# Cross-attention and feed-forward on one core: the last eight output blocks by seven block products instead of eight

### What is the reference?

```python
# x (2, 1024, 2048) f32, ctx (2, 2048, 2048) f32, weight (2048, 2048) f32, 64 centroids
def _L0_xattn_ref(x1, x2, ...):              # fake_quant: 8-bit rounding with scale and zero point
    return jnp.matmul(fake_quant(x1), fake_quant(x2))

def _L0_ffn_ref(input, weight, bias, centroids, assignments):
    x = input.reshape(-1, shape[-1])
    hits = _softmax(x @ centroids.T / 0.1) > 0.01
    query_sel, cluster_sel = jnp.any(hits, axis=1), jnp.any(hits, axis=0)
    row_sel = cluster_sel[assignments]
    dense = x @ weight.T + bias
    return jnp.where(query_sel[:, None] & row_sel[None, :], dense, 0)

x = x + _L0_xattn_ref(_layernorm(x), ctx_4096, ...)
x = x + _L0_ffn_ref(_layernorm(x), ...)
```

### What does the change do?

Output blocks 0 to 7 stay dense tiles. Blocks 8 to 15 are done in 8 rounds (first four for batch 1, then four for batch 0), each two output blocks by 1024 rows, with Strassen's form: 7 products of 128 outputs, 8 feature blocks and 512 rows, in place of 8. For that:

- 16 units of sums of the halves' rows (8 for each batch) are made by VectorE and ScalarE behind the tiles of output blocks 0 to 5 (`mix_unit`, `unit_high`), and each is stored to DRAM (1 MB).
- batch 1's sums are loaded over batch 0's halves near the end of the dense tiles; in the fourth round, the halves of batch 0 and its sums are loaded for the last four (`load_block`).
- y is stored to DRAM when it is made, and loaded tile by tile (`load_y`); VectorE no longer rebuilds it. The store of means and deviations goes.
- the weights of a round are loaded as four blocks, mixed in f32 and split (`mix_weights`, `part_high`, `part_low`); the products are added on VectorE (`add_product`).
- the tiles of blocks 6 and 7 are taken in halves: both blocks' batch 0 first, then batch 1.

```diff
-XN_SCALE = 1024.0
+XN_SCALE = 256.0
+        PRODUCTS = [(A11, "B", 0, 0), (S2, "T", 1, 0), (A12, "B", 1, 0), (S3, "T", 0, 1),
+                    (S1, "T", 0, 0), (A22, "T", 1, 1), (S4, "B", 1, 1)]
+        OP = 8
+        TILES = [(o, g) for o in range(OP - 2) for g in range(GA)]
+        TILES += [(o, g) for half in range(2) for o in range(OP - 2, OP) for g in range(GB * half, GB * half + GB)]
+        UNIT_AT = {n: u for u, n in enumerate([3] + [GA * o + g for o in range(1, OP - 2) for g in range(GA - 1)])}
 # SyncE
+            def keep_y(b, n, s):
...
+                sp.dma_start(y_d[b, n], XY[:, n, b * MB:(b + 1) * MB]).then_inc(kept[s], 16)
+            def load_y(n):
...
+                    wait(sp, stored[n % 2], 16 * (n // 2))
+                    sp.dma_start(out_sb[n % 2], y_d[b, o, :, c * G:(c + 1) * G]).then_inc(y_in[n % 2], 16)
+            def store(n):
...
+                sp.dma_start(out_t[o, :, at:at + G], out_sb[n % 2]).then_inc(stored[n % 2], 16)
+                load_y(n + 2)
+            def store_unit(u):
+                b, kk = unit_of(u)
+                wait(sp, t_saved, 16 * u)
+                wait(sp, t_step, 10 * (u + 1))
+                sp.dma_start(t_d[b, 2 * kk:2 * kk + 2].rearrange("e p m -> p e m"), mixed).then_inc(t_saved, 16)
+            for o in range(OP - 2):
+                if 2 <= o:
+                    load_w(o + 2, o % 2)
+                for n in range(GA * o, GA * o + GA):
+                    store(n)
+                    if n in UNIT_AT:
+                        store_unit(UNIT_AT[n])
+            def load_block(w, i):
+                if w != NW // 2 - 1:
+                    return
+                wait(sp, product_ready, products_of(w, i))
...
+                        sp.dma_start(dst, kept_at).then_inc(block_in[i], 16)   # four of 512 KB, rows of 1 KB
 # ScalarE
+            def unit_high(u):
+                wait(act, t_saved, 16 * u)
+                for e, (d, step) in enumerate(((d13, 1), (d24, 5))):
+                    act.wait_ge(t_step, 10 * u + step)
+                    act.activation(mixed[:, e, 0:MB], d, ACT.Copy).then_inc(t_high, 1)
 # VectorE
-            def rebuild_y(o, g):
...
+            def finish(n):
...
+                dve.tensor_tensor(t, t, q_bc[:, at:at + G], ALU.mult).then_inc(select_step, 1)
+                dve.wait_ge(y_in[n % 2], 16 * (n // 2 + 1))
+                dve.wait_ge(select_step, n + 1)
+                dve.tensor_tensor(u, u, t, ALU.add).then_inc(final_step, 1)
+            def mix_unit(u):
...
+                for l, out in ((0, d13), (1, e13)):
+                    at = (2 * b + l) * MB
+                    dve.tensor_tensor(out.rearrange("p (c m) -> p c m", c=2), rows[:, :, at + G:at + MB],
+                                      rows[:, 0, at:at + MB].rearrange("p (c m) -> p c m", c=2), ALU.subtract).then_inc(t_step, 1)
+                for l, mix13, mix24 in ((0, d13, d24), (1, e13, e24)):
...
+                    dve.tensor_tensor(mix24[:, 0:G], half(l, 1, 1), mix13[:, 0:G], ALU.subtract).then_inc(t_step, 1)
...
+                    dve.tensor_tensor(mix24[:, G:MB], half(l, 1, 0), mix24[:, 0:G], ALU.subtract).then_inc(t_step, 1)
+                for e, d in enumerate((d13, d24)):
+                    dve.wait_ge(t_high, 2 * u + e + 1)
+                    dve.tensor_tensor(mixed[:, e, MB:2 * MB], d, mixed[:, e, 0:MB], ALU.subtract).then_inc(t_step, 1)
+                for e, l in enumerate((e13, e24)):
...
+                    dve.tensor_tensor(mixed[:, e, MB:2 * MB], mixed[:, e, MB:2 * MB], l, ALU.add).then_inc(t_step, 1)
+            for o in range(2, OP - 2):
+                out_scale(o, o % 2)
+                max_w(o + 2, o % 2)
+                for g in range(GA):
+                    finish_and_mix(o, g)
+                scale_w(o + 2, o % 2)
+                low_w(o + 2, o % 2)
...
+            for w in range(NW):
+                m = first_tile(w)
+                t = [t_out[(m + r) % 2] for r in range(4)]
+                pair_max(w + 1)
+                dve.wait_ge(s1_ready, w + 1)
+                add_product(w, 1, 0, s1_sb, s2_sb)
+                pair_scale(w + 1)
+                add_product(w, 2, 1, s1_sb, t[0], m)
+                mix_weights(w + 1)
+                finish(m)
...
 # TensorE
-                    for g in range(GA):
-                        pe.wait_ge(masked_ready, GA * (2 * j + s - 2) + g + 1)
-                        dense(s, g)
+            for n in range(2 * GA, len(TILES)):
+                o, g = TILES[n]
+                pe.wait_ge(wlo_ready, o + 1)
+                pe.wait_ge(masked_ready, tile_no(o - 2, g) + 1)
+                dense(o % 2, g)
+            def product(w, i):
...
+                for k in range(KH):
...
+                    pe.matmul(acc, p_hi[i][:, k, :], hi, start=(k == 0), stop=False)
+                    pe.matmul(acc, p_hi[i][:, k, :], lo, start=False, stop=False)
+                    last = pe.matmul(acc, p_lo[i][:, k, :], hi, start=False, stop=(k == KH - 1))
+            for w in range(NW):
+                for i in range(NP):
+                    product(w, i)
```

More of the change, by code:

```diff
@@ L161, in bass_xattn_ffn @@
         cidx_i = sb("cidx_i", [P, C], I32)
+        BANK_READ = [0, 1, 2, 3, 5, 6, 7]
+        pst = bnst[:, :, :, :].rearrange("p a b c -> p (a b c)")
+        pair_w = [pst[:, 8 * n:8 * n + 8] for n in range(2)]
+        pair_bits = [pst[:, 16 + n:17 + n].bitcast(I32) for n in range(2)]
+        pair_osc = [pst[:, 20 + 2 * n:22 + 2 * n] for n in range(2)]
         ps = [ctx.enter_context(nc.psum_tensor(f"ps{i}", [P, G], F32)) for i in range(8)]
@@ L293, in feed0 @@
                         load_xT(0, 2 * i + 2 + p, p)
+                keep_y(0, i - 1, (i - 1) % 2)
             load_x(MT + 2, 0)
[L296 to L299, removed]
+            for i in range(1, MT - 2):
+                feed0(i, i % 2)
             feed0(MT - 2, 0, rows=False)
@@ L309, in _ @@
             load_xT(1, 0, 0)
+            late = list(range(MT - 1, NT))
             def feed1(n, p):
@@ L313, in feed1 @@
                 load_ctx(NT + n + 2)
-            with sp.Fori(0, NT // 2 - 1) as i:
-                for p in range(2):
-                    feed1(2 * i + p, p)
+                for m in late[2 * n:2 * n + 2]:
+                    keep_y(0, m, m % 2)
+                if n >= 5:
+                    keep_y(1, n - 5, (n - 5) % 2)
+            for n in range(NT - 2):
+                feed1(n, n % 2)
             load_xT(1, NT - 1, 1)
@@ L322, in _ @@
             sp.dma_start(w_f[0], w_t[0]).then_inc(w_in[0], 16)
+            for n in range(NT - 7, NT - 2):
+                keep_y(1, n, n % 2)
             wait(sp, attn_ready, T_ALL * GB)
             sp.dma_start(w_f[1], w_t[1]).then_inc(w_in[1], 16)
+            for n in range(NT - 2, NT):
+                keep_y(1, n, n % 2)
             def load_w(o, s):
@@ L330, in load_w @@
                 sp.dma_start(w_f[s], w_t[o]).then_inc(w_in[s], 16)
-            def store(o):
-                for g in range(GA):
-                    wait(sp, final_step, GA * o + g + 1)
-                    sp.dma_start(out_t[o, :, g * G:(g + 1) * G], out_sb[g % 2]).then_inc(stored[g % 2], 16)
+            def load_y(n):
+                if n < NTILES:
+                    b, o, c = PIECES[n]
+                    wait(sp, stored[n % 2], 16 * (n // 2))
+                    sp.dma_start(out_sb[n % 2], y_d[b, o, :, c * G:(c + 1) * G]).then_inc(y_in[n % 2], 16)
@@ new lines, in _ @@
+            b_area = XYh[:, :, 2 * MB:4 * MB].rearrange("p (a r k) (l c m) -> p a r k l c m", a=2, r=2, l=2, c=2)
+            t_area = XYh[:, :, 0:2 * MB].rearrange("p (k e) (l c m) -> p k e l c m", e=2, l=2, c=2)
+            b_kept = xn_d.rearrange("(a r k) p (l c m) -> p a r k l c m", a=2, r=2, l=2, c=2)
+            t_kept = t_d[0].rearrange("(k e) p (l c m) -> p k e l c m", e=2, l=2, c=2)
+            def load_block(w, i):
+                if w != NW // 2 - 1:
+                    return
+                wait(sp, product_ready, products_of(w, i))
+                _, area, r, c = PRODUCTS[i]
+                for a in range(2):
+                    for l in range(2):
+                        if area == "B":
+                            dst, kept_at = b_area[:, a, r, :, l, c, :], b_kept[:, a, r, :, l, c, :]
+                        else:
+                            half = slice(HALF * a, HALF * (a + 1))
+                            dst, kept_at = t_area[:, half, r, l, c, :], t_kept[:, half, r, l, c, :]
+                        sp.dma_start(dst, kept_at).then_inc(block_in[i], 16)
@@ L337, in _ @@
+            wait(sp, lo_ready, NT)
+            for q in range(4):
+                sp.dma_start(xn_d[4 * q:4 * q + 4].rearrange("n p m -> p n m"), XYh[:, 4 * q:4 * q + 4, 0:2 * MB]).then_inc(xn_saved, 16)
             load_w(2, 0)
             load_w(3, 1)
[L340 to L348, removed]
@@ L349, in _ @@
-            for o in range(OT - 2, OT):
-                store(o)
```

(222 more changed lines are left out.)

198 lines of the change are left out of this document (134 added, 64 removed).

### What did one profiled run look like?

The page is one execution under the profiler, slowest core; times in us unless marked ns, Lnnn a source line. Parts: engine busy times, 40 slices in busy tenths (PEclk is TensorE's granted clock), DMA queues, the critical chain, the costliest instruction groups (busy, mean ns, idle before and its releaser), DMA issues.

```text
span 1001.4 us, 13690 instructions
## 1 busy us (share of the span) xinstructions
PE 939.4 (94%) x4938; PEld 441.2 (44%) x4938; DVE 614.2 (61%) x998; ACT 313.3 (31%) x314; POOL 172.3 (17%) x99
## 2 busy tenths in 40 slices
PE   0689999999899999799999999999999999999998
PEld 0234444444364455344444444444444444444443
DVE  7887666976789998788363552534435344354323
ACT  2556567986825353121011010110101101011000
POOL 0014333772237493000000000000000000000000
PEclk9989999999999999899999999999999999999999
DMA  7877874765612002022021020210102101020000
GB/s 306 304 272 276 307 257 170 252 219 166 224 43 84 1 1 85 32 95 84 32 74 63 21 73 21 73 63 31 63 21 73 63 31 63 21 73 21 31 21 31
DMA packets 32499, 103.80 MB, mean 104 GB/s; under 512 B 5584, under 2 KB 5584, under 8 KB 30288
## 3 DMA queue, kind: packets, MB, share of 16 engines
q1 hardware_dynamic: 32336, 103.32, 29.3%
q0 software_dynamic: 128, 0.02, 0.1%
HBM read 86.53 MB, written 16.79 MB: 103 GB/s over the span
## 4 chain that ended last, share of the span: by engine, by line
PE 81%; DVE 13%; issue 3%; ACT 2%; DVEq 1%; DMA 1%; ACTq 0%; SPq 0%; POOL 0%; POOLq 0%
PE ps L1197 20%; PE ps L1343 20%; PE ps L1345 20%; PE ps L1344 20%; DVE XY L836 2%; DVE XY L783 2%; DVE bnst L715 1%; DVE R L986 1%; DVE RX L794 1%; ACT XY L503 1%; DVE wst L979 1%; DVE RX L825 1%; DMA XY<-in_x 1%; ACT XY L471 1%; DVE XY L763 0%
## 5 line engine op out<-in xcount | busy, mean ns | idle before, releaser
L1343 PE MATMUL ps<-XY,R 128*128 128x512 f16 x1024 | 389.1, 380 | 9.8 <-DVE R L986 7.4
L1344 PE MATMUL ps<-XY,R 128*128 128x512 f16 x1024 | 388.9, 380 | 0.0
L1345 PE MATMUL ps<-XY,R 128*128 128x512 f16 x1024 | 388.9, 380 | 0.0
L658 ACT ACTIVATE acc<-ps,rsel,osc 128x512 f32<-128x512 f32 x63 | 48.8, 780 | 473.7 <-PE ps L1345 439.7
L1131 DVE TENSOR_TENSOR acc<-acc,RQ 128x512 f32<-128x512 f32 x63 | 43.4, 689 | 244.0 <-ACT acc L658 244.0
L1343 PEld LDWEIGHTS ps<-XY,R 128*128 128x128 f16 x1024 | 100.4, 98 | 129.6 <-issue 11.0
L1345 PEld LDWEIGHTS ps<-XY,R 128*128 128x128 f16 x1024 | 100.4, 98 | 121.4 <-issue 1.1
L1344 PEld LDWEIGHTS ps<-XY,R 128*128 128x128 f16 x1024 | 100.4, 98 | 118.7 <-issue 1.2
L1197 PE MATMUL ps<-R,RQ 128*128 128x512 f16 x512 | 112.9, 382 | 5.6 <-DVE XY L763 5.2
L372 POOL PARTITION_ALL_REDUCE wst<-wst x14 | 7.8, 556 | 492.5 <-DVE wst L979 469.6
L1197 PEld LDWEIGHTS ps<-R,RQ 128*128 128x128 f16 x512 | 50.2, 99 | 68.2 <-DVE XY L763 6.2
(11 more groups left out here) (158 smaller groups left out, 835.6 us busy)
## 6 DMA issues: line engine op xcount, KB each, us to landing
RC<-in_ctx_t SPq DMA_DIRECT2D x64, 512.0 KB, 4.5
XY<-in_x SPq DMA_DIRECT2D x16, 1024.0 KB, 7.5
XY<-in_xT SPq DMA_DIRECT2D x32, 512.0 KB, 5.4
out_t<-RQ SPq DMA_DIRECT2D x64, 256.0 KB, 2.0
RC<-in_w_t SPq DMA_DIRECT2D x8, 1024.0 KB, 5.0
R<-in_w_t SPq DMA_DIRECT2D x8, 1024.0 KB, 6.0
RX<-row_stats SPq DMA_DIRECT2D x1, 2048.0 KB, 6.7
RX<-in_cent_t SPq DMA_DIRECT2D x1, 512.0 KB, 4.3
```

What stands on the lines that cost most here:

```text
L658: act.activation(t_out[g % 2], ps[banks[s][g]][:, :], ACT.Identity, scale=osc[:, s, :], bias=bcol(o)).then_inc(masked_ready, 1)
L1343: pe.matmul(acc, w_hi[s][:, k, :], hi, start=(k == 0), stop=False)
L1344: pe.matmul(acc, w_hi[s][:, k, :], lo, start=False, stop=False)
L1345: return pe.matmul(acc, w_lo[s][:, k, :], hi, start=False, stop=(k == NK - 1))
```

### What were the times without the change?

| what | value |
|---|---|
| time, median of 3 runs (lowest to highest) | 1002.37 us (1000.31 to 1004.37) |
| profiled execution, its own time / its span | 1003.27 us / 1001.4 us |
| busy: PE, DVE, ACT, POOL | 939.4, 614.2, 313.3, 172.3 us |
| PE busy in 600 to 700 us of the span, granted clock | 100.00 us, 1.00 |
| DVE busy in the same 100 us | 42.79 us |
| largest PE waits | 25.8 us at the start; 7.4 us for the low half of output block 2 |
| DMA: bytes; peak slice of 25 us | 103.80 MB; 307 GB/s |

### What happened to the run time?

The kernel now needs 0.66% less time.

| what | before | after |
|---|---|---|
| time, median of 7 runs (lowest to highest) | 1002.62 us (1000.31 to 1008.78) | 996.68 us (993.61 to 1000.58) |
| ratio after / before, 95% interval | | 0.9934 [0.9906, 0.9962] |
| profiled execution: time / span | 1003.27 / 1001.4 us | 995.81 / 994.0 us |
| busy PE, DVE, ACT, POOL | 939.4, 614.2, 313.3, 172.3 us | 903.0, 744.7, 392.9, 143.7 us |
| DMA | 103.80 MB, 104 GB/s | 192.19 MB, 193 GB/s |

The change makes the kernel 0.7% faster, some 6 us, although it takes 41.6 us of matmuls away. The page's 40 slices of the changed kernel show where TensorE stands still that ran through before: the slices 20, 25 and 35 of 40.

The account below looks back on a forecast made before the run. TensorE was taken to bound the kernel from output block 2 on, with VectorE taking over in blocks 2 to 7. The sum 1002 - 41.6 - 2 + 1 + 48 + 3 gave 1010 us; predicted 1008 us, range 978 to 1030.

Parts of the forecast that it names:

- the exchange: Fourth round: loading 14 MB in rows of 1 KB may stop TensorE for 0 to 20 us, say 3.
- the gain before block 2: Before output block 2: the first finished tile no longer rebuilds y, so the block starts some 2 us earlier.
- TensorE's loss in blocks 2 to 7: VectorE becomes the bound there, reaching block 7 after 235 us where TensorE wants it after 187; 48 us lost.
- An eighth of the last 32 tiles' matmuls goes: Output blocks 8 to 15: the products take 41.6 us of matmuls off TensorE.
- A unit of sums: VectorE, behind the dense tiles: each unit takes 8.2 us, 131 us for all 16.
- the prediction's own ten pieces: VectorE operations in one unit: three with an f32 operand (1.25 us each), two pairs of halves, three f16 (0.69 each).
- The 10 us for a unit's wait on the store of the last one: Before block 7's low half: a unit's high half waits until the last unit is stored, 10 us.
- The 5 us for GpSimd: VectorE's wait for GpSimd before the low half of block 7, 5 us.
- The term for late weight loads: Blocks 2 to 7: SyncE first waits for the store of the block before to land, 16 us in all.
- In the rounds VectorE keeps up: Output blocks 8 to 15: VectorE needs some 30 us of 36 in the rounds.
- The way out that the prediction named: Blocks 2 to 7: added waits hide behind each other, VectorE reaches block 7 after 205 us; loss 18 us, time 978.
- the 1: At the kernel's end: one added scaling step, +1 us.

### Why was the prediction wrong?

The prediction was 1008 us with slower as the likeliest outcome, and the kernel became 0.7% faster. The main cause of what was measured: the products take 41.6 us of matmuls away, and more than that, some 47 us, is lost again where TensorE stands still (26.2 us for two low halves of weights, 10.9 us in the exchange of the fourth round) and in the slow clock behind it. What makes the kernel faster all the same is the keeping of y in DRAM together with the loop of GpSimd that was written out: 12.5 us by themselves.

Two steps of the prediction failed by their size, in one direction: the gain before block 2, put at 2 us, was 12.5 us, and TensorE's loss in blocks 2 to 7, put at 48 us, was 31 us. A third, the exchange, erred the other way.

- *An eighth of the last 32 tiles' matmuls goes, 41.6 us.* Right. The products run at the old pace (280 matmuls in 60 us with the exchange left out). Without the 16 units of sums, but with the gain from y and the exchange's stops still in it, the kernel took 966.78 us, 0.9604 of the time before, 40 us less, where 41.6 + 12.5 - 15 gives 39.
- *Block 2 starts 2 us earlier, since the first tile no longer rebuilds y.* This step failed most in proportion. With the keeping of y alone, loops written out and all matmuls in place, the kernel took 992.45 us, 0.9875 of the time before, 12.5 us less. The rebuilding, the one thing that the step names, gave some 1.3 us, so that was right. Everything else before block 2 was taken to stay, also the 6.6 us that VectorE waited there for GpSimd's maximum, a wait that is 0.55 us in the changed kernel. With this one loop of GpSimd written out in the kernel before, the ratio was 0.9931, 7 us less. The second maximum in the trace of before, on which GpSimd began 0.2 us after VectorE had ended (427.58 against 427.37 us), would have said that the wait belongs to the first result in the loop. In the traces the gain is 6.0 us of that wait, 3.2 us of a second stage that ended earlier (for a cause that stays open), the 1.3 us, and 2.2 us of slow clock behind the old stop in front of block 2.
- *VectorE takes the bound over in blocks 2 to 7 and costs TensorE 48 us, about half of it already at block 4.* The mechanism and both places were right, the size was not: VectorE ended the low half of block 7 215 us after the low half of block 2 (402.6 to 618.0), not 235, and TensorE waited 12.8 and 13.4 us and lost 4.7 us by the slow clock, 31 us. Three terms were too large. A unit of sums took 7.3 us, not 8.2 (14 us over 16 units): the prediction's own ten pieces add up to 7.9 us, and instructions in a row start some 0.1 us before the record of the last ends (411.39 us, where the record that began at 410.25 lasts 1.22), so summed records overstate a chain. The 10 us for a unit's wait on the store of the last one were 0.5 us on VectorE. The 5 us for GpSimd do not occur in VectorE's waits after 400 us. The term for late weight loads was too small (24.2 us, not 16). Together these corrections take 235 to 214 us.
- *The waits for weight loads are part of it.* Right, and more than part: with SyncE's loads issued three tiles earlier, and nothing else changed, the kernel took 973.02 us (0.9673 of the time before), 26 us less than the changed kernel, and TensorE's waits for a low half fell from 26.2 to 4.4 us. With the units left out instead, VectorE still waits 20.6 us for late loads, but TensorE no longer waits for a low half. The loss needs both: the units use up the slack, and the order of SyncE's queue overdraws it.
- *In the rounds VectorE keeps up.* Right: with the exchange left out TensorE waits for nothing in the rounds, and VectorE is busy 60.2 of the 80 us from 800 to 880.
- *The exchange costs 3 us, out of 0 to 20.* Mis-sized. With it left out the kernel took 983.45 us (0.9774 of the time before), 16 us less than the changed kernel. In the changed kernel SyncE waits 7.6, 8.1 and 8.9 us for stores to land in between the exchange's loads, of which the prediction says nothing. Whether SyncE's order or the 14 MB themselves made the loads late was not tried.
- *The slow clock behind a stop* was in no term. It is 4.7 us of the 31 and 4.1 us of the 16.

The way out that the prediction named, VectorE at block 7 after 205 us and 978 us in all, did not come about either: it took 215 us. (By the prediction's own sum, 1010 us less 30, it would be 980 us; and the forecast of 1008 us stands 2 us below the same sum.)

With the measured sizes the sum gives 1002.6 - 41.6 - 12.5 + 1 + 31 + 16 = 996.5 us, and 996.68 us was measured. That it closes to 0.2 us is partly luck, since the 12.5 alone are uncertain by some 3 us and the 1 was not measured by itself. The errors of -10.5 and -17 us outweighed the +13 us; that the range held the time rests on this partial cancelling, and the direction was wrong.

### What carries over to other kernels?

When work is moved from the bounding engine to one with slack, add up the second engine's chain up to each thing that the first waits for, waits included, and look for the queue that feeds it: here an order of four loads was worth 26 us, four times what the whole change brought. SyncE took its work strictly in order, so a load that another engine needs soon belonged ahead of the stores whose landing SyncE waits for. A wait that stands once in a trace, and not at the later passes of the same code, is not a price of the operation; find what is special about the first pass before it is carried into a sum. A stop of TensorE cost more than its length in these runs: 1.8 to 2.5 us more behind stops of 6.5 to 13.4 us, 1.7 us behind stops of 2.1 to 4.2 us, nothing behind one of 1.3 us.

### What did the runs show of the hardware?

- GpSimd's first result in a loop came some 6 us later than without the loop: VectorE waited 6.59 us for it with the loop in the kernel before, 0.55 us with only this loop written out (and in the changed kernel), and 6.42 us with the loop and GpSimd free for 58 us beforehand. The second result in the loop had no such delay. The Trainium skill, page "Runtime: NRT & Kernel Launch", section "Instruction fetch mechanics", says that a taken branch out of the prefetched window makes the engine fetch code before it goes on; no run here shows what GpSimd fetched, only that the loop is what costs, and that 58 us in front of the first result did not hide it.
- The same 16 comparisons on GpSimd took 36.23 us in the kernel before, beside VectorE's passes over batch 1 (2.26 us for each comparison; VectorE's pairs of passes followed each other every 2.3 us), and 7.44 us when they started 9 us earlier, before these passes. The Trainium skill, page "SBUF — State Buffer", section "SBUF: two separate sides", says that GpSimd shares a pair of ports with VectorE's operations on two SBUF inputs, as an exclusive lock, so that the loser waits for a whole instruction. The trace agrees as far as it goes: VectorE's passes have two inputs in SBUF, and GpSimd got through about one comparison for each pair of them; the lock itself is not in the trace. On the time it had no effect that can be told from noise (ratio 0.9988 [0.9971, 1.0004]).
- A tensor_tensor of 1024 elements took 683 ns where both operands and the result were f16 (L1370) and 1220 ns where one was f32 (L1367). The Trainium skill, page "VectorE: DVE Perf Modes", section "What auto-detection actually checks", gives twice the rate to operations whose tensors are all 16 bits wide and read in steps of one; the trace agrees in kind, with 1.8 times for the whole instruction.
- 88 MB more of DMA, some 26 MB of it in the first 320 us (by the mean rates of 305 GB/s against 288 GB/s to 150 us and 165 GB/s from there), did not slow the first stages: from 150 to 300 us DMA was busy 0.88 of the time, against 0.54 before, and TensorE was busy 144.16 us of these 150, against 142.28.
- TensorE's granted clock fell to the 1.2 GHz level behind stops: in the 5 us behind stops of 12.8, 13.4 and 6.5 us it was 0.53, behind one of 7.4 us (the kernel before) 0.57, behind one of 3.5 us 0.66 (the same behind stops of 4.2 and 2.1 us with the weight loads issued earlier), and behind one of 1.3 us (the kernel before with the one loop written out) 1.00.
